# Attention with two-term fp32r matmuls: one ring of three PSUM banks for maxima and jobs, full-width row transposes, a spread second normalisation

### What does this kernel compute?

```python
# x is [2, 2048, 256], 16 heads of 64, latent width 64
x = x + attn(layernorm(x))
x = x + mixture(layernorm(x))     # two rounds of routed and shared experts, not touched here

def attn(x):
    q = einsum('bld,dhk->blhk', x, Wq)
    latent = einsum('bld,dc->blc', x, Wkv_down)
    k, v = einsum('blc,chk->blhk', latent, Wk_up), einsum('blc,chk->blhk', latent, Wv_up)
    s = einsum('bqhd,bkhd->bhqk', q, k) / sqrt(64)
    p = softmax(where(causal, s, -inf))
    return einsum('bqhd,hdo->bqo', einsum('bhqk,bkhd->bqhd', p, v), Wout)
```

### What does the change do?

The maxima and the jobs of all turns take the three banks 7, 3 and 4 in turn, in the order in which TensorE does them; each waits until the use three places before it has been read. Reads of jobs are counted apart for ScalarE and VectorE. In a step the first use comes before the scores, the second between scores and latents, any others behind the latents. The row transposes take 128 columns: the maxima now stand in the first four columns of a tile whose other columns hold the masks. In turn 6 the second sequence's moments are taken in two parts and its normalisation in four per group, in steps of their own.

```diff
-MOMENTS_AT = {6: 0, 16: 1, 37: 2, 52: 3}
-RSTD_AT = {8: 0, 18: 1, 39: 2, 54: 3}
-NORM_AT = {11: 0, 24: 1, 42: 2, 61: 3}
+MOMENTS_AT = {3: (0, 0), 5: (0, 2), 15: (1, 0), 17: (1, 2), 34: (2, 0), 37: (2, 2), 49: (3, 0), 52: (3, 2)}
+RSTD_AT = {7: 0, 19: 1, 39: 2, 54: 3}
+NORM_AT = {9: (0, 0), 11: (0, 1), 12: (0, 2), 14: (0, 3), 21: (1, 0), 23: (1, 1), 26: (1, 2), 28: (1, 3),
+           41: (2, 0), 42: (2, 1), 44: (2, 2), 46: (2, 3), 57: (3, 0), 59: (3, 1), 62: (3, 2), 64: (3, 3)}
...
+ON_ACT = ("row", "proj")
+JOB_KINDS = ["row"] * FIRST_JOBS + [j[1] for jobs in JOBS for j in jobs]
+
+
+def act_jobs(job):
+
+    return sum(1 for kind in JOB_KINDS[:job] if kind in ON_ACT)
+
+
+def dve_jobs(job):
+
+    return sum(1 for kind in JOB_KINDS[:job] if kind not in ON_ACT)
+
+
+RING_BANKS = (7, 3, 4)
+
+
+def ring_at(s, p):
+
+    jobs = [("job", JOBS_BEFORE[p] + n, j) for n, j in enumerate(JOBS[p]) if j[0] == s]
+    return [("max", MAXES * pair + m, (pair, m)) for pair, m in maxes_at(s, p)] + jobs
+
+
+RING_USES = [("job", FIRST_JOBS - 1), ("max", LEAD - 2), ("max", LEAD - 1)] + [
+    use[:2] for p in range(TURNS) for s in range(STEPS) for use in ring_at(s, p)]
+RING_PLACE = {use: n for n, use in enumerate(RING_USES)}
+
+
+def max_bank(n):
+
+    return RING_BANKS[1 + n % 2] if n < LEAD else RING_BANKS[RING_PLACE["max", n] % 3]
+
+
+def job_bank(job):
+
+    return RING_BANKS[0] if job < FIRST_JOBS else RING_BANKS[RING_PLACE["job", job] % 3]
...
-        mx = sb("mx", [P, 2, TPB])
+        mx = T["mask_rows"][:, :, 0:TPB]
...
+                def ring_free(use):
+
+                    kind, n = RING_USES[RING_PLACE[use] - 3]
+                    if kind == "max":
+                        pe.wait_ge(S["max_read"], n + 1)
+                    elif JOB_KINDS[n] in ON_ACT:
+                        pe.wait_ge(S["bank_read"], act_jobs(n + 1))
+                    else:
+                        pe.wait_ge(S["bank_taken"], dve_jobs(n + 1))
+
+                def job_free(job):
+                    if job >= FIRST_JOBS:
+                        ring_free(("job", job))
+                    elif job:
+                        pe.wait_ge(S["bank_read"], job)
...
-                    pe.transpose(ps[0:TPB, BANK, 0:P], mx[:, b % 2, :], T["ident"][:, :]).then_inc(S["bank_made"], 1)
+                    job_free(job)
+                    pe.transpose(ps[:, job_bank(job), 0:P], T["mask_rows"][:, b % 2, 0:P], T["ident"][:, :]).then_inc(S["bank_made"], 1)
...
-                    if not first:
+                    if n >= LEAD:
+                        ring_free(("max", n))
+                    elif not first:
                         pe.wait_ge(S["max_read"], n - 1)
-                    pe.matmul(ps[:, MAX_BANK + n % 2, 0:w], qa[:, b, head, j * P:(j + 1) * P],
+                    pe.matmul(ps[:, max_bank(n), 0:w], qa[:, b, head, j * P:(j + 1) * P],
                               khs[seq][:, at:at + w], start=True, stop=True).then_inc(S["max_scored"], 1)
...
+                def fill_bank(p, use, n, what):
+                    if use == "max":
+                        max_scores(*what)
+                        return
+                    _, kind, a, b = what
+                    if kind == "row":
+                        row(p + a, b, n)
+                    elif kind == "proj":
+                        project(p + 1, b, n)
...
                 def turn(p, first, last):
                     if p == PAIRS:
-                        pe.wait_ge(S["bank_read"], JOBS_BEFORE[p])
+                        pe.wait_ge(S["bank_read"], act_jobs(JOBS_BEFORE[p]))
+                        pe.wait_ge(S["bank_taken"], dve_jobs(JOBS_BEFORE[p]))
                         pe.wait_ge(S["filled"], 6)
                     for s in range(STEPS):
-                        for pair, m in maxes_at(s, p):
-                            max_scores(pair, m)
-                        for job, (_, kind, a, b) in jobs_at(s, p):
-                            if kind == "row":
-                                row(p + a, b, job)
-                            elif kind == "proj":
-                                project(p + 1, b, job)
-                            elif kind == "turn":
-                                turn_next(a, b, job)
-                            elif kind == "lat":
-                                latents_next(a, job)
-                            else:
-                                values_next(a, job)
+                        uses = ring_at(s, p)
+                        for use in uses[:1]:
+                            fill_bank(p, *use)
                         scores(s, p, first)
+                        for use in uses[1:2]:
+                            fill_bank(p, *use)
                         if s >= LAG:
                             use_latents(p, s - LAG)
                         elif not first:
                             use_latents(p - 1, STEPS + s - LAG)
+                        for use in uses[2:]:
+                            fill_bank(p, *use)
...
+                def moments_next(g, j):
                     dve.wait_ge(S[f"loaded{g}"], 2 * DMA)
                     if g:
                         dve.wait_ge(S["x_normed"], KT + TPB * g)
-                    for j in range(0, TPB, 2):
-                        n = KT + TPB * g + j
-                        dve.wait_ge(S["mean"], n)
-                        for k in range(2):
-                            dve.bn_stats(st_next[:, k, :], x_next[:, TPB * (g % 2) + j + k, :]).then_inc(S["stats"], 1)
-                        for k in range(2):
-                            dve.wait_ge(S["stats"], n + k + 1)
-                            dve.bn_aggr(mv_next[:, j + k, :], st_next[:, k, :]).then_inc(S["mean"], 1)
-
-                def norm_next(g):
-                    dve.wait_ge(S["rstd"], QB + g + 1)
-                    for j in range(TPB):
-                        row = x_next[:, TPB * (g % 2) + j, :]
-                        dve.tensor_scalar(row, row, mv_next[:, j, 0:1], mv_next[:, j, 1:2],
-                                          ALU.subtract, ALU.mult).then_inc(S["x_normed"], 1)
-
-                def x_lo_next(g, dt):
+                    n = KT + TPB * g + j
+                    dve.wait_ge(S["mean"], n)
+                    for k in range(2):
+                        dve.bn_stats(st_next[:, k, :], x_next[:, TPB * (g % 2) + j + k, :]).then_inc(S["stats"], 1)
+                    for k in range(2):
+                        dve.wait_ge(S["stats"], n + k + 1)
+                        dve.bn_aggr(mv_next[:, j + k, :], st_next[:, k, :]).then_inc(S["mean"], 1)
+
+                def norm_next(g, j):
+                    if j == 0:
+                        dve.wait_ge(S["rstd"], QB + g + 1)
+                    row = x_next[:, TPB * (g % 2) + j, :]
+                    dve.tensor_scalar(row, row, mv_next[:, j, 0:1], mv_next[:, j, 1:2],
+                                      ALU.subtract, ALU.mult).then_inc(S["x_normed"], 1)
...
-                    dve.tensor_tensor(xl[o], ps[:, BANK, :], f32(xh[o]), ALU.subtract).then_inc(S["bank_read"], 1)
-
-                def keys_lo_next(g):
+                    dve.tensor_tensor(xl[o], ps[:, job_bank(job), :], f32(xh[o]), ALU.subtract).then_inc(S["bank_taken"], 1)
...
+    mask_rows = sb("mask_rows", [P, 2, TPB + P])
     return {
-        "mask_kq": sb("mask_kq", [P, P]), "mask_qk": sb("mask_qk", [P, P]),
+        "mask_rows": mask_rows, "mask_kq": mask_rows[:, 0, TPB:TPB + P], "mask_qk": mask_rows[:, 1, TPB:TPB + P],
```

More of the change, by code:

```diff
@@ L192, in build_attention @@
                  "bank_made",
-                 "bank_read",
+                 "bank_read", "bank_taken",
                  "q_hi", "q_lo", "q_copy",
@@ L240, in build_attention @@
         kh, kl, va, vc = khs[0], kls[0], vas[0], vcs[0]
-        SCORE_BANK, MAX_BANK, Y_BANK, BANK = 0, 3, 5, 7
+        SCORE_BANK, Y_BANK = 0, 5
         TURN_BANKS = [(0, 1), (2, 5)]
@@ L312, in split_waits @@
             if off:
-                return jobs_to(p, "proj", 1, g), STEPS * p + block_end(2 * g + 1) + 1
-            return (jobs_to(p - 1, "proj", 1, g), STEPS * p) if p else (project_job(g) + 1, None)
+                return act_jobs(jobs_to(p, "proj", 1, g)), STEPS * p + block_end(2 * g + 1) + 1
+            return (act_jobs(jobs_to(p - 1, "proj", 1, g)), STEPS * p) if p else (project_job(g) + 1, None)
         def halves(ap):
@@ L486, in project @@
                         pe.wait_ge(S["staged"], 2 * DMA * (pair - PAIRS + 1))
-                    if not isinstance(job, int) or job > 0:
-                        pe.wait_ge(S["bank_read"], job)
+                    job_free(job)
                     c = slice(BLK * qb, BLK * (qb + 1))
@@ L491, in project @@
                     for n, (a, m, dt) in enumerate(terms):
-                        mm = pe.matmul(ps[:, BANK, :], a[:, dt, :], m[:, dt, c], start=n == 0, stop=n == len(terms) - 1)
```

(65 more changed lines are left out.)

### What did one profiled run look like?

How to read it: one execution, slowest core, us unless ns; L and a number is a source line. 1 busy time by engine, 2 the same in 40 slices (tenths; PEclk the granted TensorE clock), 3 DMA queues, 4 the chain that set the end, 5 groups by cost and what they waited for, 6 DMA issues and landing times. The chain is left out here.

```text
span 2806.6 us, 44938 instructions
## 1 busy us (share of the span) xinstructions
PE 2585.0 (92%) x12820; PEld 2132.2 (76%) x12820; DVE 1930.9 (69%) x4167; ACT 1791.3 (64%) x3908; POOL 1865.6 (66%) x1575
## 2 busy tenths in 40 slices
PE   5999999999889999999999999989998998889885
PEld 4777777777667777777777777778887887779774
DVE  7777777777777777777777777545664454754466
ACT  3777777777667777787777777833324663226662
POOL 3888888888678788888888888822362232554225
PEclk8999999999999999999999999989998998879997
DMA  3111212112111111111111110154343442224553
GB/s 77 35 40 44 42 38 46 35 27 50 36 34 29 29 22 29 28 28 28 29 26 26 27 22 18 25 181 136 97 170 127 150 150 76 83 96 153 177 163 120
DMA packets 170930, 192.97 MB, mean 69 GB/s; under 512 B 57843, under 2 KB 143225, under 8 KB 170182
## 3 DMA queue, kind: packets, MB, share of 16 engines
q1 hardware_dynamic: 157382, 156.26, 20.2%
q0 software_dynamic: 12288, 33.57, 3.5%
q10 hardware_dynamic: 1024, 0.26, 0.0%
HBM read 116.02 MB, written 83.16 MB: 71 GB/s over the span
## 5 line engine op out<-in xcount | busy, mean ns | idle before, releaser
L343 POOL TENSOR_TENSOR pl<-pr,ph 128x512 fp32r<-128x512 f32 (+1 forms) x1024 | 1300.1, 1289 | 275.1 <-ACT ph L793 254.7
L790 ACT ACTIVATE pr<-ps 128x512 f32<-128x512 f32 (+1 forms) x1152 | 665.7, 578 | 395.6 <-PE ps L529 207.5
L1066 DVE TENSOR_REDUCE part<-ps 128x1 f32<-128x512 f32 (+2 forms) x1152 | 700.3, 619 | 121.6 <-PE ps L515 106.6
L793 ACT ACTIVATE ph<-ps 128x512 fp32r<-128x512 f32 (+1 forms) x1152 | 665.5, 578 | 0.0
L515 PE MATMUL ps<-k_hi,q_parts 128*128 128x512 f32 (+3 forms) x1280 | 474.1, 379 | 85.5 <-DVE part L1066 61.7
L528 PE MATMUL ps<-q_parts,k_hi 128*128 128x512 f32 (+1 forms) x1152 | 455.4, 395 | 0.0
L529 PE MATMUL ps<-q_row,k_lo 65*128 65x512 f32 (+1 forms) x1152 | 444.0, 385 | 0.0
L515 PEld LDWEIGHTS ps<-k_hi,q_parts 128*128 128x128 f32 x1280 | 243.1, 190 | 192.3 <-DVE part L1066 96.7
L528 PEld LDWEIGHTS ps<-q_parts,k_hi 128*128 128x128 f32 x1152 | 218.9, 190 | 48.1 <-issue 2.6
L1717 PE MATMUL ps<-exp_up,yy 128*128 x888 | 250.7, 419 | 1.9 <-ACT yy L1890 1.5
L529 PEld LDWEIGHTS ps<-q_row,k_lo 65*128 65x128 f32 x1152 | 219.0, 190 | 25.2
(11 more groups left out here) (258 smaller groups left out, 4575.6 us busy)
## 6 DMA issues: line engine op xcount, KB each, us to landing
work<-x_slots SPq DMA_DIRECT2D x148, 128.0 KB, 2.3
e_slots<-work SPq DMA_DIRECT2D x148, 128.0 KB, 1.8
y_latent<-y_sums SPq DMA_DIRECT2D x128, 128.0 KB, 2.4
yg<-y_latent SPq DMA_DIRECT2D x32, 512.0 KB, 5.1
rec<-recip_rows SPq DMA_DIRECT2D x127, 128.0 KB, 3.4
x_slots<-zero_rows SPq DMA_DIRECT2D x32, 296.0 KB, 4.0
acc_shared<-accw SPq DMA_DIRECT2D x14, 512.0 KB, 3.1
accr<-acc_shared SPq DMA_DIRECT2D x12, 512.0 KB, 4.2
```

The costliest lines, as they stand in the source:

```text
L343: eng.tensor_tensor(pl[:, s % RING, 0:w], pr[:, s % PR_RING, 0:w], f32(ph[:, s % RING, 0:w]), ALU.subtract).then_inc(sem, 1)
L790: act.activation(pr[:, s % PR_RING, 0:w], src, ACT.Exp).then_inc(S["probs"], 1)
L793: act.activation(ph[:, s % RING, 0:w], src, ACT.Exp).then_inc(S["probs_hi"], 1)
L1066: dve.tensor_reduce(dst, src[:, 0:w], AX.X, ALU.max).then_inc(S["max_read"], 1)
```

### How fast was the old version?

| what | value |
|---|---|
| time, median of 3 runs | 2802.39 us (2801.0 to 2803.34) |
| span of the profiled execution | 2806.6 us |
| TensorE matmuls, busy | 2585.0 us (92%), 12820 instructions |
| TensorE weight loads, busy | 2132.2 us (76%), 190 ns for 128 columns |
| VectorE, busy | 1930.9 us (69%) |
| ScalarE, busy | 1791.3 us (64%) |
| GpSimd, busy | 1865.6 us (66%) |
| maxima's matmuls (L515) | 474.1 us busy, 85.5 us of idle time before them |
| reductions of the maxima (L1066) | 700.3 us busy, 619 ns each |
| exponentials (L790, L793) | 578 ns each |

### What was expected?

The prediction took TensorE to bound the attention turns. From 2802 us it took 43 us of waits at the maxima and 4 us for a steadier clock, giving 2755 us, range 2730 to 2788.

### Faster or slower?

Change in run time: -3.3%.

| | before | after |
|---|---|---|
| time, median of 4 runs | 2801.69 us (2800.06 to 2803.34) | 2708.59 us (2707.65 to 2715.82) |
| ratio, 95% interval | | 0.9668 [0.9651, 0.9685] |
| profiled execution, span | 2806.6 us | 2707.2 us |
| attention's steps, first to last score matmul | 1749.8 us | 1657.0 us |

What follows compares the result with a forecast made beforehand.

Steps and rivals of the forecast that it cites:

- TensorE bounds attention, and what it loses it loses in front of the maxima: Attention turns, 1000 to 1700 us: TensorE busy 676.61 of 700 us, its remaining loss at the maxima's matmul awaiting VectorE.
- The loss there is 66 us: In front of the maxima's matmul, TensorE waits 56.4 and 9.3 us for VectorE to read a bank, 66 us in all.
- 60 to 70% of it is kept, since around the jobs the margin is no larger than before: Maxima's waits: about 43 us of the 66 us won, with no larger margin around the 201 jobs in the ring.
- Wider row transposes are worth nothing: Row transposes: loading 128 columns under a running matmul, with matmul columns unchanged, was given no gain or cost.
- Turn 6 gives 4 us more, by a steadier clock: 735 to 850 us, second sequence's normalisation: row by row work and a steadier clock than 0.94 give some 4 us more.
- The way to the other side, jobs that stop TensorE for 0.6 us each: Maxima waiting for reads of 201 jobs: 121 us added against 66 us saved, near 2857 us; chance of slower 0.07.

### Why the prediction had the mechanism and half the size

The main cause of the outcome: TensorE paces attention, and it now seldom stops in front of the maxima's matmuls for VectorE to read a bank. The forecast named this wait and took 43 us for it, and that term failed, since 72 us of it went. Counted from the starts of its matmuls it lost 90 us there before and 18 us after, 72 of the 93 us. With neither the third bank nor the new order of the step, but with the rest of the change, the kernel took 2788.3 us; with the three banks alone 2731.8 us, with the order alone 2746.8 us, with both 2708.6 us; the kernel before took 2801.7 us, and 2806 to 2807 us when measured again beside these. So the third bank is the larger part, and the order adds to it.

*TensorE bounds attention, and what it loses it loses in front of the maxima.* Right on the bound: the engines' instructions stayed the same, and attention's steps became 92.8 us shorter, as did the time (93.1 us). Right in the main on the loss: of 137 us that TensorE lost in attention, 90 us were in front of the maxima; 18 us were at the row transposes, 12 us were owed to the half clock and 16 us were small gaps.

*The loss there is 66 us.* This step failed first. 66 us was the idle time that the profile notes, and it is counted from a matmul's modelled end, 0.40 us after its start, while the next one can start after 0.23 us. Over all of attention the profile notes 70.5 us in 124 stalls, a few of which the 66 us leave out, and each of them hid about 0.17 us, some 21 us in all; from start to start the loss was 90 us. The Trainium skill says in Perfetto Trace Analysis, section Identifying the Most-Contended Engine, that matmul busy time is a poor measure of how near TensorE is to its limit, and names the busy share of its weight loads as one of two to use in its place. The trace agrees: in attention matmuls went from 95.6% busy to 98.9% (1625.86 of 1700 us, 1589.15 of 1607 us), but weight loads from 76.6% to 81.2%, a factor of 1.06 as in the stretch's length.

*60 to 70% of it is kept, since around the jobs the margin is no larger than before.* Too low: 80% went (72 of 90 us). The margin is as the forecast had it, but the stalls were not there: 81 of the 90 us lay in front of the 660 maxima that have no job among the three uses before them, and of these 3 us are left. The 591 with a job among them lost 9 us before and 15 us after, 7 us of it at 15 maxima straight behind a row transpose.

*Wider row transposes are worth nothing.* Right: with narrow ones put back the kernel took 2709.7 us. What was missed is the jobs' place. With the three banks but the old order, TensorE lost 34 us at the row transposes, and 11 us after the change; 18 us were lost there before, when jobs had a bank of their own. A transpose straight behind the maxima meets the backlog of VectorE that the maxima no longer meet. Moving the jobs alone behind the scores brought attention from 1680.8 to 1665.4 us; the full new order, which in steps with two maxima moves the second one behind the scores and the job behind the latents, brought it to 1657.0 us.

*Turn 6 gives 4 us more, by a steadier clock.* The direction was right and the size too small. In all of attention the granted clock was at the half level (1.2 GHz) for 30.5 us before and 6.6 us after, which is 10 us of TensorE's time, 7 us of it in turn 6. The cause given, the row by row normalisation, is not shown for it: putting the lumps of the normalisation back cost 6 us in that turn (121.8 to 127.9 us), with the granted clock at 0.99 as without them, so on top of banks and order the spread is worth 6 us by VectorE's waits. With neither of these it is worth about 13 us (turn 6 took 138.4 us before and 125.4 us with the spread and the wide rows alone), of which the half clock makes 4 us.

*The way to the other side, jobs that stop TensorE for 0.6 us each.* It did not come: in front of maxima and at the rows together 29 us are left, against 108 us before.

In sum, the 43 us of waits should have been 72, the 4 us of clock 10, and the nothing at the rows 7; with 4 us of small gaps, these are the 93 us. Why the clock fell more often before stays open. The time at half clock, in one execution of each, was 23.6 us with neither the three banks nor the new order, 17.0 us with the banks alone and 6.8 us with the order alone, although TensorE waited longer with the order alone than with the banks; no run changed the clock by itself.

### What carries over to other kernels?

Where the pacing engine is TensorE, take its loss from start to start of its matmuls, since the idle time that a profile notes leaves out a part of every stall, 0.17 us of 0.85 us here. Before discounting a gain, look whether the stalls lie where the discount applies: here 81 of 90 us lay elsewhere. One more buffer pays where the reader keeps up on average but comes in bursts; moving the second of two writes apart alone reached only the stall between the two and cleared half of it. After taking a stall away, look at what stands directly behind it: with the three banks alone the row transposes lost 16 us more than before, until they were moved as well.

### What did the runs show of the hardware that was not expected?

A row transpose with 128 columns of weights cost TensorE no more here than one with 4. With narrow ones put back into the kernel after, it took 2709.7 us in place of 2708.6 us, and TensorE lost 11 us at the rows in both. The loads took 82 and 142 ns in the median (least, median and most stand ahead of the starts), less than the 233 ns from the start of a matmul of 512 columns to the next. The rows are of the kernel before and of the one after:

```profile
L502 PEld LDWEIGHTS ps<-ident,mx x128: 81/82/123, 35.2 to 1793.4; 128*4 128x4 f32 x128
```

```profile
L556 PEld LDWEIGHTS ps<-ident,mask_rows x128: 137/142/223, 34.9 to 1700.4; 128*128 128x128 f32 x128
```

At the full granted clock the start behind a matmul of 512 columns followed in 0.232 to 0.233 us throughout attention, with a weight load of 188 ns for each, before and after. At the half clock it followed in 0.427 us, so half the clock cost 1.83 times the time and not twice.
